# B broadcast ahead of delta, softplus ahead of C, gate weights in other places, and GpSimd taking tile 1's outer product and a quarter of the C products

## The diff under test

Ahead of the scans, TensorE broadcasts the first quarter of B before the deltas of tiles 0 and 1, computes the remaining deltas right after B, before C, into other PSUM places, and makes gate tiles 1 to 4 earlier, 5 to 7 between the C broadcasts. ScalarE runs the second softplus before it copies C. The gate weights have other homes in SBUF, and their first half is loaded before the last head of the attention has ended. The outer product of tile 1 goes to GpSimd. For tiles 1 to 5 GpSimd multiplies states 12 to 15 by C and VectorE states 0 to 11; tile 6 stays at one half each; of tile 7 GpSimd takes states 4 to 7 and VectorE the others in quarters. Behind the scans, the old x is added to the output product by TensorE (identity times `x_res`, before the first product), the norm reads that PSUM bank, and ScalarE copies the new x aside.

```diff
+CP = 12
...
+        w_ing0 = at(r_at + 26624, "w_ing0", [P, KD, DI // 2])
+        w_ing1 = [at(r_at + 10240 + 4096 * part, f"w_ing1{part}", [P, KD, DI // 4]) for part in range(2)]
...
         @block.gpsimd
...
-            for i in range(2, DT):
-                pool.wait_ge(q["yc_ok"], parts_before(i - 1))
-                pool.wait_ge(q["du_ok"], 2 if i < 4 else 3)
-                if i >= 3:
-                    pool.wait_ge(q["y_filled"], i - 2)
+            def outer(i):
+
+                pool.wait_ge(q["du_ok"], 1 if i < 2 else 2 if i < 4 else 3)
                 pool.tensor_tensor(dBu[i % 3][:], B_b[:], du[:, i:i + 1, :].to_broadcast([P, N, T]),
                                    ALU.mult).then_inc(q["dBu_pool"], 1)
...
+            def share_of_c(i, lo, hi, scans):
+
+                n = slice(lo, hi)
+                pool.wait_ge(q["scan_ok"], 2 * i + scans)
+                pool.tensor_tensor(dBu[i % 3][:, n, :], dBu[i % 3][:, n, :], C_b[:, n, :],
+                                   ALU.mult).then_inc(q["yc_pool"], 1)
+
+            pool.wait_ge(q["bb_dve"], 3)
+            pool.wait_ge(q["bb_act"], 1)
+            outer(1)
+            outer(2)
+            for i in range(1, DT - 2):
+                share_of_c(i, CP, N, 2)
+                pool.wait_ge(q["y_filled"], i)
+                outer(i + 2)
+            share_of_c(DT - 2, N // 2, N, 2)
+            share_of_c(DT - 1, N // 4, N // 2, 1)
...
         @block.scalar
...
             decays(0, 0)
-            take_bcast(2)
             take_bcast(3)
             decays(0, 1)
+            softplus_tail(1)
             for k in range(4, 8):
                 take_bcast(k)
...
-            softplus_tail(1)
             decays(1, 0)
             decays(1, 1)
             softplus_tail(2)
-            gate_sigmoid(0)
             for i in range(2, DT):
...
                 decays(i, 0)
                 decays(i, 1)
-                if i == 2:
-                    gate_sigmoid(1)
+                if i < 4:
+                    act.wait_ge(q["delta_ok"], len(SOFT))
+                    gate_sigmoid(i - 2)
...
         @block.vector
...
+            take_bcast(0)
             softplus(0)
-            take_bcast(0)
             take_bcast(1)
...
             grow(0, 0)
+            take_bcast(2)
...
             scan(0, 0)
-            dve.wait_ge(q["bb_act"], 2)
+            dve.wait_ge(q["bb_dve"], 3)
+            dve.wait_ge(q["bb_act"], 1)
             grow(0, 1)
             dve.wait_ge(q["dBu_dve"], 2)
             scan(0, 1)
-            grow(1, 0)
-            grow(1, 1)
             softplus(1)
-            dve.wait_ge(q["bb_act"], 4)
-            times_c(0, 0, 2)
-            dve.wait_ge(q["bb_act"], 6)
-            times_c(0, 1, 2)
-            dve.wait_ge(q["dBu_dve"], 4)
+            dve.wait_ge(q["bb_act"], 3)
+            times_c(0, 0, N // 2, 1)
+            dve.wait_ge(q["bb_act"], 5)
+            times_c(0, N // 2, N, 2)
             for i in range(1, DT - 1):
-                if i >= 2:
-                    dve.wait_ge(q["dBu_pool"], i - 1)
+                dve.wait_ge(q["dBu_pool"], i)
                 scan(i, 0)
                 scan(i, 1)
...
-                times_c(i, 0, 1 if i < DT - 2 else 2)
...
+                times_c(i, 0, CP if i < DT - 2 else N // 2, 2)
+
+            dve.wait_ge(q["dBu_pool"], DT - 1)
+            scan(DT - 1, 0)
+            gate_out(DT - 3)
+            times_c(DT - 1, 0, N // 4, 1)
+            scan(DT - 1, 1)
+            gate_out(DT - 2)
+            for lo in (N // 2, CP):
+                times_c(DT - 1, lo, lo + N // 4, 2)
             gate_out(DT - 1)
             dve.wait_ge(q["y2_used"], DT)
-            chain(dve.tensor_tensor(x_res[:], banks[2][:, :], x_res[:], ALU.add))
             norm_rows(2)
...
         @block.tensor
...
+            pe.wait_ge(q["spn_ok"], 3)
+            broadcast(0)
             pe.wait_ge(q["dt_ok"], 1)
             pe.wait_ge(q["dt_one"], 1)
             delta_products(0)
-            gate_tile(3)
-            pe.wait_ge(q["spn_ok"], 3)
-            for k in range(4):
+            broadcast(1)
+            broadcast(2)
+            pe.wait_ge(q["delta_ok"], 1)
+            broadcast(3)
+            delta_products(1)
+            delta_products(2)
+            for k in (4, 6):
+                gate_tile(k + 1 if k == 4 else k)
+                if k == 6:
+                    gate_tile(k + 1)
                 broadcast(k)
-            delta_products(1)
-            pe.wait_ge(q["wing_late"], 16)
-            for i in range(4, DT):
-                gate_tile(i)
-            for k in range(4, 8):
-                broadcast(k)
+                broadcast(k + 1)
...
+                    pe.matmul(banks[2][:, :], ident[:], x_res[:], start=True, stop=False)
```

More of the change, by code:

```diff
@@ L150, in build @@
         w_inu = at(vl_at + ZB, "w_inu", [P, KD, DI])
-        w_ing = [at(r_at + 2048 + 8192 * half, f"w_ing{half}", [P, KD, DI // 2]) for half in range(2)]
+        w_ing0 = at(r_at + 26624, "w_ing0", [P, KD, DI // 2])
+        w_ing1 = [at(r_at + 10240 + 4096 * part, f"w_ing1{part}", [P, KD, DI // 4]) for part in range(2)]
         mam = Row(r_at + 2048)
@@ L163, in build @@
         delta = at(q_at + 4096, "delta", [P, DT, T])
-        sig = at(mid + 8192, "sig", [P, DT, T])
+        sig = at(vl_at + 20480, "sig", [P, DT, T])
         d_diag = at(kl_at + tail + D * 4, "d_diag", [P, DT, P])
@@ L194, in build @@
             "ssm_filled rms_ok spn_ok tr_filled dt_ok dt_one diag_ok delta_filled dl_a delta_ok du_ok "
-            "bb_filled bb_act bb_dve zero_ok dA_ok dBu_dve dBu_pool scan_ok yc_ok yc_pool y_filled y2_ok y2_used x2_ok "
+            "bb_filled bb_act bb_dve zero_ok dA_ok dBu_dve dBu_pool scan_ok yc_ok yc_pool y_filled x_new y2_ok y2_used x2_ok "
             "gate_filled up_filled fs_a h_part down_filled fin_ok act_seq dve_seq"
@@ L316, in bcast, with z_of @@
                     banks[(0, 1, 4, 5)[k % 4]][:, :].rearrange("p (i t) -> p i t", i=4))
+        def z_of(k):
+            bank, col = ((5, 0), (6, 2 * T), (7, 0))[k]
+            return banks[bank][:, col:col + (SOFT[k][1] - SOFT[k][0]) * T].rearrange("p (i t) -> p i t", t=T)
         def parts_before(i):
@@ L394, in _ @@
                     sp_q.wait_ge(q["wing_in"], 16)
-                    sp_q.wait_ge(q["wing_late"], 16)
+                    sp_q.wait_ge(q["wing_late"], 32)
                     sp_q.wait_ge(q["wx_in"], 48)
@@ L566, in _ @@
                     elif hd == KV - 1:
-                        act.wait_ge(*scaled(max(u for u in range(len(units)) if slots[u] == 0)))
-                        for dst, src, done in ((w_ing[0][:], A["w_in"][:, :, DI:DI * 3 // 2], "wing_in"),
-                                               (w_x[:], A["w_x"], "wx_in"),
+                        for dst, src, done in ((w_x[:], A["w_x"], "wx_in"),
                                                (w_dt[0:R, :], A["w_dt"], "wx_in"), (w_dt[R:R + 1, :], A["dt_bias"], "wx_in"),
-                                               (w_ing[1][:], A["w_in"][:, :, DI * 3 // 2:2 * DI], "wing_late")):
+                                               (w_ing1[0][:], A["w_in"][:, :, DI * 6 // 4:DI * 7 // 4], "wing_late"),
+                                               (w_ing1[1][:], A["w_in"][:, :, DI * 7 // 4:2 * DI], "wing_late")):
                             act.dma_start(dst, src).then_inc(q[done], 16)
+                if s == (KV - 1) * KT + LAG + 9:
+                    act.wait_ge(*projected(KV - 2))
+                    act.dma_start(w_ing0[:], A["w_in"][:, :, DI:DI * 3 // 2]).then_inc(q["wing_in"], 16)
                 for item in step_extra[s]:
@@ L629, in softplus_tail @@
                 sl = slice(*SOFT[k])
[L630 to L633, removed]
+                act.wait_ge(q["delta_filled"], k + 1)
+                chain(act.activation(sig[:, sl, :], z_of(k), ACT.Abs))
                 chain(act.activation(sig[:, sl, :], sig[:, sl, :], ACT.Exp, scale=-1.0))
@@ L656, in _ @@
             decays(0, 0)
-            take_bcast(2)
             take_bcast(3)
             decays(0, 1)
+            softplus_tail(1)
             for k in range(4, 8):
                 take_bcast(k)
-            act.wait_ge(q["bb_act"], 6)
-            act.wait_ge(q["bb_dve"], 2)
+            act.wait_ge(q["bb_act"], 5)
+            act.wait_ge(q["bb_dve"], 3)
             for part in range(2):
                 act.activation(decay(1, part)[:, :, 0:1], dA0[:, 0:N // 2, 0:1], ACT.Copy)
-            softplus_tail(1)
             decays(1, 0)
@@ L681, in _ @@
             take_nT(2)
+            act.wait_ge(q["xn_ok"], 6)
+            act.activation(x_res[:], banks[2][:, :], ACT.Copy).then_inc(q["x_new"], 1)
             for m in range(ffn_groups()):
@@ L699, in norm_rows @@
             def norm_rows(k):
-                chain(dve.bn_stats(stats[:, 0:6], x_res[:]))
+                x = x_res[:, :] if k < 2 else banks[2][:, :]
+                chain(dve.bn_stats(stats[:, 0:6], x))
```

(50 more changed lines are left out.)

## The computation

```python
x = x + xattn(layernorm(x), ctx)
# Mamba: L = 128 steps, 1024 channels, N = 16 states
u, gate = split(h @ W_in.T)                    # h = layernorm(x)
u = silu(causal_conv4(u) + conv_b)
dt, B, C = split(u @ Wx.T)                     # 32, 16, 16 columns, each rmsnormed
delta = softplus(dt @ Wdt.T + dt_bias)
state = exp(delta * A) * state + (delta * u) * B      # for each step in turn
y = sum_n(state * C) + u * D_param
x = x + (y * silu(gate)) @ W_out.T
x = x + ffn(layernorm(x))
```

## Baseline

| | us |
|---|---|
| median of 3 runs (lowest to highest) | 369.23 (369.16 to 371.89) |
| the profiled execution's own time | 374.83 |
| its span in the trace | 373.0 |
| PE busy in the span | 341.1 (91%) |
| DVE busy | 245.7 (66%) |
| POOL busy | 197.5 (53%) |
| ACT busy | 185.6 (50%) |

### Profiler output for the unedited kernel

How to read it: one execution, slowest core, us unless ns; L and a number is a source line. 1 busy time by engine, 2 the same in 40 slices (tenths; PEclk the granted TensorE clock), 3 DMA queues, 4 the chain that set the end, 5 groups by cost and what they waited for, 6 DMA issues and landing times.

```text
span 373.0 us, 5622 instructions
## 1 busy us (share of the span) xinstructions
PE 341.1 (91%) x2053; PEld 289.3 (78%) x2053; DVE 245.7 (66%) x389; ACT 185.6 (50%) x445; POOL 197.5 (53%) x157
## 2 busy tenths in 40 slices
PE   3999999999999999999999999879967687999996
PEld 2899999999878777787676676778966576879962
DVE  2836554757689687868764564474979999865610
ACT  4244434334366764576477653354599757121000
POOL 1565667579036751999777796478045477200000
PEclk9999999999999999999999999896968999999999
DMA  7644401200075479877896976969500000073000
GB/s 260 183 149 141 137 7 58 71 0 2 12 283 101 132 193 324 243 158 199 250 356 211 309 200 203 375 202 326 203 0 1 2 1 0 2 220 119 2 0 28
DMA packets 25725, 52.79 MB, mean 142 GB/s; under 512 B 3009, under 2 KB 17473, under 8 KB 25186
## 3 DMA queue, kind: packets, MB, share of 16 engines
q1 hardware_dynamic: 23920, 47.84, 41.7%
q10 hardware_dynamic: 1778, 4.59, 3.6%
HBM read 52.16 MB, written 0.26 MB: 141 GB/s over the span
## 4 chain that ended last, share of the span: by engine, by line
PE 75%; DVE 13%; ACT 4%; issue 3%; POOL 2%; ACTq 1%; POOLq 1%; DMA 1%; DVEq 0%; PEldq 0%
PE bank L978 15%; PE bank L980 14%; PE bank L979 14%; PE bank L1260 7%; DVE dBu L910 5%; PE bank L1014 4%; PE bank L1243 3%; PE bank L1035 3%; PE bank L1003 2%; DVE dBu L916 2%; PE bank L1184 2%; PE bank L1230 2%; PE bank L1151 2%; PE bank L1064 1%; PE bank L1142 1%
## 5 line engine op out<-in xcount | busy, mean ns | idle before, releaser
L836 DVE TENSOR_TENSOR PL<-bank,PH 128x512 fp32r<-128x512 f32 x68 | 46.5, 688 | 24.1 <-ACT bank L557 20.4
L556 ACT ACTIVATE PH<-bank 128x512 fp32r<-128x512 f32 x68 | 40.7, 599 | 42.5 <-PE bank L980 42.5
L767 DVE TENSOR_REDUCE part_max<-bank 128x2 f32<-128x512 f32 (+1 forms) x72 | 44.1, 656 | 3.5 <-PE bank L1014 3.3
L471 POOL TENSOR_TENSOR dBu<-B_b,du 128x2048 f32<-128x2048 f32 x6 | 27.2, 4535 | 29.4 <-DVE dBu L916 29.4
L1230 PE MATMUL bank<-dBu,ident 128*128 128x128 f32 x256 | 34.9, 300 | 6.8 <-DVE dBu L916 6.6
L557 ACT ACTIVATE bank<-bank 128x512 f32<-128x512 f32 x68 | 40.3, 593 | 0.0
L1230 PEld LDWEIGHTS bank<-dBu,ident 128*128 128x128 f32 x256 | 33.2, 213 | 8.3 <-DVE dBu L916 7.8
L650 ACT ACTIVATE bank<-delta,a_par 128x127 f32<-128x127 f32 x112 | 33.1, 352 | 8.2 <-DVE dBu L910 8.2
L439 POOL TENSOR_SCALAR HH<-c_raw 128x1024 fp32r<-128x1024 f32 x7 | 19.4, 2772 | 25.2 <-PE bank L980 21.7
L910 DVE TENSOR_TENSOR_SCAN dBu<-bank,dBu 128x1024 f32<-128x1024 f32 x14 | 31.3, 2274 | 0.0
L978 PE MATMUL bank<-PH,VH 128*97 128x512 f32 x68 | 29.7, 437 | 0.0
(11 more groups left out here) (173 smaller groups left out, 810.0 us busy)
## 6 DMA issues: line engine op xcount, KB each, us to landing
c_raw<-in_ctx SPq DMA_DIRECT2D x8, 512.0 KB, 5.0
w_gate<-in_gate_w SPq DMA_DIRECT2D x4, 896.0 KB, 10.1
w_up<-in_up_w SPq DMA_DIRECT2D x4, 896.0 KB, 10.0
w_raw<-in_wq SPq DMA_DIRECT2D x4, 768.0 KB, 5.4
WO<-in_wo SPq DMA_DIRECT2D x4, 768.0 KB, 9.1
w_dn<-in_down_w SPq DMA_DIRECT2D x3, 768.0 KB, 12.2
w_inu<-in_w_in ACTq DMA_DIRECT2D x1, 2048.0 KB, 11.9
w_ing<-in_w_in ACTq DMA_DIRECT2D x2, 1024.0 KB, 12.7
```

The source lines that it names most:

```text
L471: pool.tensor_tensor(dBu[i % 3][:], B_b[:], du[:, i:i + 1, :].to_broadcast([P, N, T]), ALU.mult).then_inc(q["dBu_pool"], 1)
L556: act.activation(PH[s % NP][:], scores[s % 3][:, :], ACT.Exp, scale=SCALE)
L767: last = dve.tensor_reduce(part_max[:, 2 * m:2 * m + 2, j], bk[:, 0:2 * w].rearrange("p (g t) -> p g t", g=2), AX_X, ALU.max)
L836: dve.tensor_tensor(PL[s % NP][:], scores[s % 3][:, :], PH[s % NP][:].bitcast(F32), ALU.subtract).then_inc(q["pl_ok"], 1)
```

## Timing with the edit

Change in run time: +2.4%.

| | before | after |
|---|---|---|
| median, us | 370.56 (369.16 to 373.57, 4 runs) | 380.71 (379.37 to 381.26, 4 runs) |
| ratio, 95% interval | | 1.0241 (1.0201 to 1.0281) |
| profiled execution / its span, us | 374.83 / 373.0 | 381.26 / 379.4 |
| DVE busy, us | 245.7 | 258.0 |
| POOL busy, us | 197.5 | 217.9 |

A forecast was written before the change was run, and what follows sets the result against it. It took VectorE to bound the kernel, with rounds of about 6.75 us. Terms of -2.5 us ahead, +2.5 to 3 in rounds and tile 7, -1 to -1.7 at the end gave about -1 us: 368.2 us, range 361.5 to 375.5.

The forecast's parts named there:

- such products exclude each other: VectorE and GpSimd products of SBUF tiles: a VectorE product took 1.25 us instead of 0.42 beside a GpSimd product.
- grows from 6.75 to 7.5 us: Rounds: C product 1.7 us, GpSimd's quarter about 1.2 and outer product 4.53 run one after another; two or three rounds lengthen.
- the new order ahead of the scans: Ahead of the scans: gate products leave the chain before C, VectorE gives up tile 1's outer product; 4 to 5 us sooner.
- the term for the stretch up to the scans of tiles 1 and 2: Ahead of the scans: tile 1's outer product on GpSimd blocks VectorE's outer products, so perhaps 2.5 us of 4 to 5 remain.
- the strongest way to the other side: Tiles 0 and 1: GpSimd gets in with 4.53 us between two waiting VectorE products, in each; about 376 us.
- the saving at the end: Last tile and behind the scans: finer quarters and the addition of x gone save 1 to 1.7 us.
- The term of +2.5 to 3 us for the rounds and the change to tile 7: Rounds and tile 7: two or three rounds get 0.7 us longer, which with tile 7's change costs 2.5 to 3 us.
- its case with everything kept: Whole kernel: if all savings ahead of, in and behind the rounds were kept, about 361 to 362 us; not expected.

## Afterwards

### Why the prediction was wrong

The change gave GpSimd the outer product of tile 1 and, in tiles 1 to 5, a quarter of each C product. The main cause of the 2.4% is that GpSimd's products take turns with those of VectorE's products that read two SBUF tiles, and that the change lets GpSimd's 4.5 us outer products go ahead of VectorE's on the path of the scans. VectorE's second half of tile 0's outer product, the C halves of tile 0 and the C product of tile 1 took 5.48, 6.70 and 6.05 us in the changed kernel, where 1.20, 2.35 and 1.74 would do: 12.9 us in three places. Making GpSimd wait there and in tiles 2 to 5, with all its work left, brought 380.7 us to 369.3; reading VectorE's C operand from PSUM instead of SBUF, with the order left, brought 366.3.

- That such products exclude each other was right. The Trainium skill, "SBUF — State Buffer", section "Who interferes with whom", states that a VectorE instruction with two SBUF inputs contends with a GpSimd instruction that reads SBUF, for a port pair that it calls "an exclusive lock", and that a VectorE instruction with at most one SBUF input, outside the 2-port perf modes, does not contend. The run with the PSUM operand agrees, 1.74 us beside an outer product instead of 6.05.
- That a round (the two scans and the C product of one tile) grows from 6.75 to 7.5 us where no gate work fills it was about right: rounds of 6.77 and 6.76 became 7.34 and 7.35, and those with gate work stayed (7.49 and 7.48 became 7.35 and 7.34). Before, VectorE's scans and C product make the round, 4.46 + 2.28 = 6.74 us; after, GpSimd's instructions follow without a gap and the round is the sum of the products that take turns, 1.27 + 1.7 + 4.53 = 7.5.
- That the new order ahead of the scans is worth 4 to 5 us was about right: with GpSimd's division as before and the rest kept, the kernel took 366.6 us, 5.5 below the 372.06 of before in the same set of runs. It needs no help of GpSimd: VectorE still made tile 1's outer product there.
- The step that failed is the term for the stretch up to the scans of tiles 1 and 2, where 2.5 of these 4 to 5 us were to remain. It allowed some 2 us for GpSimd's outer product of tile 1 standing in VectorE's way, and nothing for the C products of tiles 0 and 1: it took VectorE's waiting products to go first. They went second each time and lost 4.28, 4.35 and 4.31 us. In the traces tile 1's scan started only 1.57 us earlier than before, instead of 7.95 with GpSimd's division as before, and tile 2's 2.79 us later instead of 7.95 earlier. The trace of before lies 4.3 us above its median, and since from tile 1's scan to the end it has 97.6 us and the trace with the old division 97.2, these 4.3 us probably lie ahead of that scan; against a before at its median, tile 1's scan would then start some 2 us later and tile 2's some 6.5 us later, an estimate from these times.
- The prediction named this case as the strongest way to the other side, at 376 us, just outside its range of 361.5 to 375.5. It should have been the likeliest: in the changed program the outer product of tile 1 waits only for B and for du (delta times u) of tiles 0 and 1, and those of tiles 2 and 3 no longer wait for the C products of tiles 0 and 1. Its price was too low because it counted two waits of 4.53 us where the trace has three of some 4.3, and because the saving at the end did not come.
- The term of +2.5 to 3 us for the rounds and the change to tile 7 came out about right, though not by the rounds: from tile 2's scan to tile 7's first it was 34.2 us before and 37.3 after, of which the rounds make 0.9. (The five quarters of a C product that were to leave VectorE are 2.85 us, not some 2.5, so its case with everything kept comes to 360 to 361 us rather than 361 to 362; the forecast did not use it.) The rest is tile 6, whose C half on VectorE waited for GpSimd's half (3.40 us instead of 1.2), so tile 7's scan started 7.89 us after tile 6's instead of 5.69.
- The saving of 1 to 1.7 us at the end did not come: from tile 7's first scan to the statistics of the norm the trace has 12.0 us, where before, with the addition of x, it had 11.7. The first quarter of tile 7 waited 1.1 us for GpSimd's as well (1.79 us instead of 0.68), and normalising from PSUM took 1.00 us instead of 0.74. Where VectorE did not wait, with its C operand in PSUM, the same stretch took 10.4 us, 1.3 less than before, so the saving was there and the waits took it.

### What to carry to other kernels

Before work moves from VectorE to GpSimd, sum VectorE's products of two SBUF tiles and GpSimd's products in one round: here they ran one after another, and work that moved only became longer (0.57 us of VectorE became 1.27 us). Then ask of every long GpSimd instruction which VectorE instruction can find it running, and order it behind that one by a semaphore; such waits alone were worth 11.4 us here. Where one VectorE operand can stay in PSUM, the wait can go away altogether: VectorE's C product of tile 1 took 1.74 us instead of 6.05.

### What the runs showed that was not expected

Who goes next when both engines have something ready: in the places looked at here, the one that had waited longer. VectorE's second C half of tile 0 was ready when the first ended (the last C had been copied by 263.0 us), yet the outer product that had begun to wait at 267.34 us ran first; and in tile 1 GpSimd's next instruction followed at once on its quarter, yet VectorE's du, waiting since 278.88 us, ran first and GpSimd's outer product took 0.4 us more than its 4.53. In tile 6 a few hundredths of a microsecond decided. Before, VectorE's C half began 0.08 us ahead of GpSimd's, and GpSimd's waited:

```profile
316.32 1.22 DVE L916 TENSOR_TENSOR dBu<-dBu,C_b 128x1024 f32<-128x1024 f32 x1
...
316.40 3.35 POOL L476 TENSOR_TENSOR dBu<-dBu,C_b 128x1024 f32<-128x1024 f32 x1
```

After, VectorE's began 0.03 us behind (319.99 and 319.96 us), and it was VectorE's that waited, 3.40 us beside 2.35.

The scan is on either side of the line, by its decays: with decays in PSUM it took 4.46 us with an outer product of 4.53 us beside it, but the first scan of tile 0, whose decays lie in SBUF, held the outer product that came behind it up from 4.53 to 6.44 us.
